# Packed queries and block-diagonal keys in layers 1 and 3, and feed-forward phases with the next up-projection ahead of the down-projection

## The edit

Queries and keys lose the padded slots: a slot of 32 rows now holds `WIDE` = two (layer 1) or four (layer 3) heads, and both layers project two tiles of queries and two of keys per group. ScalarE writes each key tile `WIDE` times into `k_t`, each time scaled by a column that is one on the rows of one head and zero on the others, so that one product of a slot of queries with a block of `k_t` gives the scores of `WIDE` heads side by side. A step still covers eight blocks of 128x128 scores, `EACH` batches of `2 * WIDE` heads. Layer 3 no longer splits queries and keys into high and low parts, and its scores take F32 operands. The context, the values and the attention output have two buffers, VectorE does the work on projected tiles between the masking and the maximum, and the table `when` is new. The feed-forward phase is written out without the loop, with two sets of normalised inputs and gelu outputs, and the down-projection of a group is issued behind the up-projection of the next.

```diff
-    H, DH, SLOT = (16, 16, 32) if first else (32, 8, 32)
+    H, DH = (16, 16) if first else (32, 8)
     KV = 16 if first else 8
-    QT, KTILES = (4, 4) if first else (8, 2)
-    NQD, PG = H // 4, H // 2
+    QT = D // P
+    WIDE = 32 // DH
+    UNIT = 8
+    EACH = UNIT // (2 * WIDE)
...
-        when = {"q1": 0, "k1": 0, "q2": 2, "k2": 2, "q3": 4, "k3": 4, "q0": -2, "k0": -2, "t0": -7, "t1": -7,
-                "v0": 3, "v1": 3, "a0": PG + 5, "a1": PG + 5, "o0": PG + 7, "o1": PG + 7}
-        STATS, RSTD, NORM, ROUND = -10, -9, -8, -3
+        when = {"k1": 0, "q1": 1, "t0": -6, "t1": -5, "k0": -4, "v0": -3, "q0": -2, "v1": -1,
+                "a0": PG + 5, "a1": PG + 6, "o0": PG + 8, "o1": PG + 9}
...
-        when = {f"q{u}": 2 * u - 2 for u in range(QT - 1)}
-        when.update({"q7": 11, "t0": -4, "t1": -4, "k0": -3, "k1": 1, "v0": 3, "a0": PG + 5, "a1": PG + 5,
-                     "o0": PG + 7, "o1": PG + 7})
-        Y_STATS, Y_RSTD, Y_NORM, Y_SCALE, Y_SHIFT = PG + 9, PG + 10, PG + 11, PG + 12, PG + 13
+        when = {"k1": 2, "q1": 4, "k0": -9, "t0": -6, "t1": -5, "q0": -3, "v0": -1,
+                "a0": PG + 5, "a1": PG + 6, "o0": PG + 8, "o1": PG + 9}
+        Y_STATS, Y_RSTD, Y_NORM, Y_SCALE, Y_SHIFT = PG + 10, PG + 11, PG + 12, PG + 13, PG + 14
...
+    def unit(s):
+
+        G, r = divmod(s, PG)
+        if first:
+            return G, r // GROUP, r // 2 % 2 * 2, r % 2
+        return G, r // (2 * GROUP), r // 2 % GROUP, r % 2
...
+        cT = t.sb("cT", [P, 2, GROUP, 2, KT, P], F32R)
...
-        qk = t.sb("qk", [P, QT + KTILES, TOK], F32 if first else F32R)
-        v = t.sb("v", [P, GROUP, KV, 32])
-        s_sb = t.sb("s_sb", [P, RING, 2, TOK])
-        peak = t.sb("peak", [P, RING, 2 * GROUP])
-        probs = t.sb("probs", [P, 8, TOK])
+        q_t = t.sb("q_t", [P, QT, TOK])
+        k_t = t.sb("k_t", [P, QT, GROUP, WIDE, P])
+        v = t.sb("v", [P, 2, GROUP, KV, 32])
...
-                    u, j = (n, 0) if kind == "q" else (QT + n, 1)
-                    bias = cols[:, C_BIAS + u:C_BIAS + u + 1]
-                    at = ready[kind, n, G]
-                    act.wait_ge(q_sum if kind == "q" else k_sum, G * (QT if kind == "q" else KTILES) + n + 1)
-                    if first:
-                        if G > 0:
-                            act.wait_ge(scored, (G - 1) * PG + 2 * n + 2)
-                        act.activation(qk[:, u], ps[:, :], ACT.Identity, bias=bias).then_inc(stacked, 1)
+                    act.wait_ge(q_sum if kind == "q" else k_sum, G * QT + n + 1)
+                    if G > 0:
+                        act.wait_ge(scored, (G - 1) * PG + (n + 1) * (PG // QT))
+                    if kind == "q":
+                        act.activation(q_t[:, n], ps[:, :], ACT.Identity, bias=cols[:, C_Q + n:C_Q + n + 1])\
+                            .then_inc(q_set, 1)
                     else:
-                        if at > 2:
-                            act.wait_ge(stacked, at - 2)
-                        act.activation(top[:, at % 2], ps[:, :], ACT.Identity, bias=bias).then_inc(topped, 1)
-                        act.wait_ge(topped, at)
-                        act.activation(full[:, at % 2], top[:, at % 2].bitcast(F32), ACT.Identity, bias=bias,
-                                       scale=cols[:, C_MASK + j:C_MASK + j + 1]).then_inc(biased, 1)
+                        for i in range(WIDE):
+                            at = C_K + n * WIDE + i
+                            act.activation(k_t[:, n, :, i], ps[:, :].rearrange("p (b k) -> p b k", b=GROUP),
+                                           ACT.Identity, bias=cols[:, at:at + 1],
+                                           scale=cols[:, C_PICK + i:C_PICK + i + 1]).then_inc(k_set, 1)
...
-                elif kind in "qk" and not first:
-                    at = ready[kind, n, G]
-                    dve.wait_ge(biased, at)
-                    dve.tensor_tensor(qk[:, n if kind == "q" else QT + n], ps[:, :], full[:, at % 2], ALU.add)\
-                        .then_inc(stacked, 1)
...
-                    dve.scalar_tensor_tensor(s_sb[:, s % RING], psS[:, :, :], SCALE,
-                                             mask[:, G % 2].rearrange("p (a n) -> p a n", a=1)
-                                             .to_broadcast([P, 2, TOK]), ALU.mult, ALU.add).then_inc(masked, 1)
-                    dve.wait_ge(masked, s + 1)
-                    dve.tensor_reduce(peak[:, s % RING], s_sb[:, s % RING].rearrange("p h (b k) -> p (h b) k", b=GROUP),
-                                      AX.X, ALU.max).then_inc(peaked, 1)
+                    dve.scalar_tensor_tensor(s_sb[:, s % RING].rearrange("p (h e) k -> p h (e k)", e=EACH), psS[:, :, :].rearrange("p i (a n) -> p (i a) n", a=WIDE), SCALE,
+                                             mask[:, G % 2, b * P:(b + EACH) * P].rearrange("p (a n) -> p a n", a=1)
+                                             .to_broadcast([P, 2 * WIDE, EACH * P]), ALU.mult, ALU.add).then_inc(masked, 1)
                 for args in uses_at(s - 1):
                     use(*args)
+                if 0 <= s < UNITS:
+                    dve.wait_ge(masked, s + 1)
+                    dve.tensor_reduce(peak[:, s % RING], s_sb[:, s % RING], AX.X, ALU.max).then_inc(peaked, 1)
...
-                    G, r = divmod(s, PG)
-                    qt, half = divmod(r, 2)
-                    kt = qt if first else qt // 4
-                    pe.wait_ge(stacked, max(ready["q", qt, G], ready["k", kt, G]))
+                if 0 <= s < UNITS:
+                    G, tile, b, half = unit(s)
+                    pe.wait_ge(q_set, G * QT + tile + 1)
+                    pe.wait_ge(k_set, (G * QT + tile + 1) * WIDE)
                     if s >= 1:
                         pe.wait_ge(masked, s)
-                    for b in range(GROUP):
-                        at = slice(b * P, (b + 1) * P)
+                    for e in range(EACH):
+                        at = slice((b + e) * P, (b + e + 1) * P)
                         for i in range(2):
-                            slot = slice((2 * half + i) * SLOT, (2 * half + i + 1) * SLOT)
-                            ins = pe.matmul(psS[:, i, at], qk[slot, qt, at], qk[slot, QT + kt, at],
+                            slot = slice((2 * half + i) * 32, (2 * half + i + 1) * 32)
+                            out = psS[:, i].rearrange("p (a e k) -> p a e k", a=WIDE, e=EACH)
+                            ins = pe.matmul(out[:, :, e], q_t[slot, tile, at], k_t[slot, tile, b + e],
                                             start=True, stop=True)
                     ins.then_inc(scored, 1)
...
-                    for b in range(GROUP):
-                        at = slice(b * P, (b + 1) * P)
-                        for m in range(4):
-                            head = 4 * (n % NQD) + m if first else 4 * (n % NQD // 4) + m
-                            ins = pe.matmul(psO[32 * m:32 * m + 32, at], v[:, b, head, :],
-                                            probs[:, (4 * n + m) % 8, at], start=True, stop=True)
+                    if first:
+                        for e in range(2):
+                            for j in range(2):
+                                for m in range(4):
+                                    at = slice((2 * e + j) * P, (2 * e + j + 1) * P)
+                                    ins = pe.matmul(psO[32 * m:32 * m + 32, at], v[:, G % 2, b + e, 8 * tile + 4 * j + m, :],
+                                                    probs[:, (2 * n + j) % 4, (2 * m + e) * P:(2 * m + e + 1) * P],
+                                                    start=True, stop=True)
+                    else:
+                        for i in range(4):
+                            ins = pe.matmul(psO[32 * i:32 * i + 32, :], v[:, G % 2, b, 4 * tile + i, :],
+                                            probs[:, (2 * n + i // 2) % 4, i % 2 * TOK:(i % 2 + 1) * TOK],
+                                            start=True, stop=True)
                     ins.then_inc(pved, 1)
...
+        hT = [ln.hT, t.sb("hT_odd", [P, 2, KT, TOK], F32R)]
         act_out = t.sb("act_out", [P, 2, TOK])
-        y = t.sb("y", [P, 2, FT, TOK], F32R)
+        y = t.sb("y", [P, 2, 2, FT, TOK], F32R)
...
+                    if n == HALF and g + 1 < NG:
+                        affine(g + 1)
...
+                    if n == 1 and g + 1 < NG:
+                        dve.wait_ge(ln.s_turned, (g + 1) * KT)
                         ln.dve_normalise(dve, g + 1, lambda b: x(g + 1, b))
-                if not last:
-                    ln.dve_lo(dve, g + 1)
-                dve.wait_ge(x_biased, g + 1)
-                for m in range(2):
-                    dve.wait_ge(outp, g * 2 + m + 1)
-                    ins = dve.tensor_tensor(X[:, bass.ds(g * GROUP + 2 * m, 2), :],
-                                            psO[m][:, :].rearrange("p (b d) -> p b d", b=2), xb[:, 2 * m:2 * m + 2],
```

(163 more changed lines are left out.)

130 lines of the change are left out of this document (61 added, 69 removed).

## What the kernel has to compute

```python
# layer 1 (D=256, H=16, HD=16); then a feed-forward part with the tanh gelu
h = layer_norm(x)
q, k, v = h @ q_w + q_b, ctx @ k_w + k_b, ctx @ v_w + v_b
x = x + softmax(mask(q_head @ k_head.T / sqrt(16))) @ v_head @ cproj_w + cproj_b
x = x + gelu(layer_norm(x) @ fc_w + fc_b) @ proj_w + proj_b          # 256 -> 1024 -> 256
# layer 2 (two cross-attentions of 16 heads of 128), then a feed-forward part with the exact gelu
# layer 3 (NH=32, KVH=8, HD=8: four query heads share a key head)
q = x @ Wq + bq;  k = ctx @ Wk + bk;  v = ctx @ Wv + bv
out = softmax(q_head @ k_head.T / sqrt(8) + mask) @ v_head @ Wo + bo
x = layer_norm(out + x) * gamma + beta
```

## Where the time went without the edit

| | |
|---|---|
| median of 3 runs | 2179.26 us (2178.9 to 2185.3) |
| profiled execution: its own time | 2174.59 us |
| profiled execution: span | 2172.5 us |
| TensorE busy | 1943.9 us, 89% |
| VectorE busy | 1143.7 us, 53% |
| ScalarE busy | 1196.2 us, 55% |
| GpSimd busy | 795.7 us, 37% |
| granted TensorE clock, mean | 0.965 |

### Its profile

One profiled execution on the slowest core, in us unless ns is written; L12 is line 12 of the kernel. 1 busy time (PEld: TensorE's weight loads), 2 busy tenths in 40 slices (PEclk: granted clock), 3 DMA queues, 4 the chain that ended last, 5 costly groups with the idle time before them and its releaser, 6 DMA issues. The chain is left out here.

```text
span 2172.5 us, 39437 instructions
## 1 busy us (share of the span) xinstructions
PE 1943.9 (89%) x15104; PEld 1634.7 (75%) x15104; DVE 1143.7 (53%) x2006; ACT 1196.2 (55%) x2511; POOL 795.7 (37%) x613
## 2 busy tenths in 40 slices
PE   6999976988794999999999999999999889788885
PEld 4666655777683888888888888888888768676774
DVE  5999975755651333333334433343433264477875
ACT  4888873433422656566656566666665442355553
POOL 1000003433214454444545445444543121345455
PEclk9999997999896999999999999999999989899998
DMA  2000002000104111212123122112121000100000
GB/s 100 24 23 24 24 18 85 22 20 1 61 0 171 49 69 54 93 68 98 49 78 117 59 88 78 69 69 78 69 78 40 1 33 0 57 17 25 21 11 20
DMA packets 34799, 111.93 MB, mean 52 GB/s; under 512 B 3520, under 2 KB 12736, under 8 KB 30016
## 3 DMA queue, kind: packets, MB, share of 16 engines
q1 hardware_dynamic: 34624, 109.52, 14.5%
HBM read 103.22 MB, written 6.29 MB: 50 GB/s over the span
## 5 line engine op out<-in xcount | busy, mean ns | idle before, releaser
L40 PE MATMUL l_psW<-l_hT,l_w 128*128 128x512 f32 x1056 | 295.8, 416 | 34.8 <-DVE l_attT L864 12.1
L1371 POOL TENSOR_TENSOR l_w<-stage,l_w 128x1024 fp32r<-128x1024 f32 x96 | 228.2, 2379 | 269.0 <-ACT l_w L1410 269.0
L1442 ACT ACTIVATE l_probs<-l_psS,l_peak 128x129 f32<-128x129 f32 x512 | 181.3, 367 | 178.8 <-DVE l_peak L1505 178.2
L756 POOL TENSOR_TENSOR l_s_sb<-l_s_sb,l_peak 128x1024 f32<-128x1024 f32 x96 | 183.3, 1910 | 249.1 <-DVE l_peak L915 249.1
L40 PE MATMUL l_psW<-l_cT,l_w 128*128 128x512 f32 x912 | 243.8, 403 | 2.1 <-DVE l_hT L848 2.1
L40 PEld LDWEIGHTS l_psW<-l_hT,l_w 128*128 128x128 f32 x1056 | 189.1, 192 | 72.9 <-DVE l_attT L864 13.3
L40 PE MATMUL l_psW<-l_w,l_cT 128*128 128x512 f32 (+2 forms) x960 | 234.3, 384 | 0.0
L1388 POOL TENSOR_TENSOR l_probs<-l_probs,l_rden 128x512 f32<-128x512 f32 x128 | 133.7, 1045 | 240.5 <-DVE l_rden L1508 240.2
L40 PE MATMUL l_psW<-l_w,l_attT 128*128 128x256 f32 x1728 | 212.5, 283 | 4.9 <-DVE l_attT L864 3.3
L40 PEld LDWEIGHTS l_psW<-l_w,l_attT 128*128 128x128 f32 x1728 | 210.2, 190 | 8.4 <-DVE l_attT L864 3.7
L40 PEld LDWEIGHTS l_psW<-l_cT,l_w 128*128 128x128 f32 x912 | 175.5, 193 | 45.2 <-DVE l_hT L848 3.1
(11 more groups left out here) (152 smaller groups left out, 3687.5 us busy)
## 6 DMA issues: line engine op xcount, KB each, us to landing
stage<-in_l_qkv SPq DMA_DIRECT2D x32, 1536.0 KB, 6.3
l_cT<-ctxT SPq DMA_DIRECT2D x16, 1024.0 KB, 5.9
l_raw_o<-in_l_o SPq DMA_DIRECT2D x32, 512.0 KB, 3.4
ctxT<-l_cT SPq DMA_DIRECT2D x16, 256.0 KB, 2.0
stage<-in_m_w SPq DMA_DIRECT2D x4, 1024.0 KB, 6.6
l_c_raw<-in_ctx SPq DMA_DIRECT2D x16, 128.0 KB, 2.4
l_vb<-in_l_vrows SPq DMA_DIRECT2D x8, 256.0 KB, 5.9
out<-l_y SPq DMA_DIRECT2D x4, 512.0 KB, 2.9
```

Source lines behind the costliest of these rows:

```text
L40: ins = pe.matmul(out, lhs(a), rhs(b), start=first and n == 0, stop=last and n == len(terms) - 1)
L756: pool.tensor_tensor(sc, sc, peak[:, s % RING].rearrange("p (n a) -> p n a", a=1) .to_broadcast([P, 2 * GROUP, P]), ALU.subtract).then_inc ...
L1371: pool.tensor_tensor(w[:, p, 1, at], src, w[:, p, 0, at].bitcast(F32), ALU.subtract).then_inc(w_lo, 1)
L1442: ins = act.activation(probs[:, s % 2, b], psS[:, b, 0:KEYS], ACT.Exp, bias=peak[:, s % 2, b:b + 1], accum_out=den[:, s % 2, b:b + 1])
```

## A guess before measuring

It took TensorE as busiest in layers 1 and 3, with VectorE becoming layer 3's limit after the change. Savings of 33 + 27 + 6 + 5 = 71 us took 2179 to 2108 us, range 2070 to 2148.

## On the chip

Change in run time: -3.7%.

The changed kernel takes 2098.47 us (2097.15 to 2099.01, four runs) against 2179.08 us of the kernel before in the same comparison: a ratio of 0.963, 95% interval 0.96 to 0.9661, 81 us faster.

A forecast was written before the change was run, and what follows sets the result against it.

The forecast's parts named there:

- the two large terms, layers 1 and 3: Stages of layers 1 and 3: removed projection work and bank waits were to save 33 us and 27 us.
- the narrower weights: At the two stage starts: narrower weights were to save 5 us.
- Layer 1, forecast 33: Layer 1: fewer query and key tiles and half the idle time for bank turnovers were to save about 33 us.
- removed matmuls: Layer 1: four of eight query and key tiles per group go, 23 us of TensorE, all on the path.
- half of the bank waits: Layer 1: with half the bank turnovers gone, half of TensorE's idle time goes, 13 us over 32 steps.
- Layer 3, forecast 27: Layer 3: 34 us of TensorE and 27 us of VectorE removed, 19 us charged for scores, 27 us counted.
- VectorE becomes the limit: Layer 3: VectorE keeps 2.4 us per step of masking and maximum, so it limits and only 27 us are counted.
- the 19 that were charged: Layer 3: scores lose the rounded operands; wider but slower products cost 0.3 us in 64 steps, 19 us.
- Feed-forward, forecast 6: Feed-forward: 15 us of waits before down-projections go, 9 given back for normalising mid up-projection, 6 us net.
- The way to the slower side: F32 scores at quarter speed, ScalarE key copies holding both banks: 96 us more, ending at 2204 us; chance of slower 0.05.

## Looking back

### Why the prediction was right

The forecast was 2108 us between 2070 and 2148, the time 2098.5. Direction and range held, and the two large terms, layers 1 and 3, were the right ones. Some reasons were not, and part of the fit is luck: in this pair of profiles the feed-forward phases gave 7 us more than forecast and the narrower weights 8 us less, which cancel.

**Main cause.** More than half of the gain, 43.2 of 77.6 us between the two profiles, is layer 1. One run separates two parts of it. With VectorE's old order in both layers and the old table of steps in layer 1 put back in the changed kernel, layer 1's stage took 193.9 us, between 177.4 changed and 220.6 before. Between the first and the last scores TensorE's idle time was back, 18.5 us against 20.2 before and 6.7 changed, while its busy time was not: 131.7 us against 156.9 and 127.7. So 16.5 us of the stage are the schedule, which lets TensorE wait less for VectorE to free a bank, and 26.7 us are there without it. That these 26.7 us are the missing tiles is read from the rows: the matmuls of queries and keys fell from 54.2 to 24.4 us, and the wider scores took 37.0 us where the narrow ones took 37.1. The double buffers were not tested by themselves. Layer 3 gave 22.5 us and the feed-forward phases 13.0; the rest of the program moved by 1.1 us against it.

**Layer 1, forecast 33, measured 43.** The forecast added 23 us of removed matmuls to half of the bank waits, 13 us; these make 36, and it wrote 33. Both mechanisms are there. TensorE's idle time between first and last scores fell by 13.5 us, near the 13 priced: the waits ahead of the query projections went from 18.8 to 0.5 us, and scores now wait 5.0 us for VectorE's mask instead of 0.5. But half as many hand-overs of banks did not do it alone: with the tiles gone and the old order and table the idle time was 18.5 us, 11.0 of it ahead of the query projections, waits for the attention output and the residual, which the new table sets apart. The forecast did not price that table. The mis-sized term is the removed matmuls: 96 of them were priced at 0.237 us each, as in a long run of the feed-forward phase, and the rows lost 29.8 us, 0.31 us each. Two runs that move this work alone do not give its price, because the clock moved with it: issuing every query and key tile twice in the changed kernel put back 13.5 us while the clock between first and last scores rose from 0.96 to 1.00, and halving the matmuls of the old one took off 11 us while it fell from 0.96 to 0.88.

**Layer 3, forecast 27, measured 22.5 (27.3 between first and last scores).** The size held, in part by luck, and the step "VectorE becomes the limit" did not. Between first and last scores VectorE is now busy for 186.9 of 239.3 us and TensorE for 226.4, and when the queries and keys of layer 3 were rounded, so that a score product is one pass and not two, that stretch fell by 26.8 us with VectorE's work unchanged. The F32 scores cost 34 us, not the 19 that were charged, and ate most of the 41 us saved on projections, where 34 were forecast. What gained is the idle time, 36 us before and 13 after. On the kernel before, removing VectorE's combination of high and low parts alone took 1.6 us off the stretch and halving the projections alone 1.0, both together 23.3; by medians the kernel gained 6.3, 14.1 and 42.6 us (half of the projections is out of layer 1 too). Each limit hid part of what the other is worth, and the change removes both. The granted clock fell in all three runs, from 0.97 to 0.92, 0.90 and 0.91, so how much of the hiding is the clock stays open. The new table is needed as well: with VectorE's old order the kernel took 2104.18 us, and with the old table in layer 3 besides 2118.35.

**Feed-forward, forecast 6, measured 13.0 in this pair of profiles.** The 1.9 us waits went, and new waits for the normalised inputs came, as said. Not foreseen: behind such a wait TensorE's clock may drop, and the following 96 matmuls then take 13.03 us and not 11.4. In the kernel before, filling the wait with useless matmuls gave 11.5 us each time. This part varies: the same wait was followed by the slow form seven times in eight in one execution and three in eight in another. In four profiled executions of kernels with the old feed-forward phases the two phases together took 237.5 to 243.8 us, in six with the new ones 230.8 to 233.3, so the gain is 4 to 13 us, and 13.0 is its upper end. Filling the waits with matmuls shortened the two phases by 11.0 us in the profile, yet the kernel as a whole was no faster (ratio 0.9994): 7.2 us went into other stages, at a lower clock in layers 1 and 3. Why they got longer stays open.

**Narrower weights, forecast 5 us gained, measured 3 lost.** Layer 1's first scores come 22.3 us after the weight copy instead of 23.6; layer 3's 21.8 instead of 17.3; both lie inside the stages of layers 1 and 3 above. In layer 3 keys are now projected first, and TensorE waits 9.1 us for the context transfer (total us, times, longest). Behind it, ahead of the first scores, it waits 2.1 us for ScalarE's key copies and spends 3.1 us on the values:

```profile
PE l_psW L40 <- DMA l_cT<-ctxT: 9.1, 1, 9.1
```

**The way to the slower side** (F32 scores at a quarter of the speed, key copies holding the banks) did not come: the score products of layer 3 take 76.6 us between first and last scores and 33.5 us in one pass, a little less than half of the speed, and TensorE waited 2.1 us in all for ScalarE's key copies in layer 3. On the rate, the Trainium skill's "Perfetto Trace Analysis", section Engine Utilization, halves TensorE's output rate for what it calls FP32_LOW_HIGH; the factor is near that of these rows, 2.3, though the trace does not name the mode.

### What to carry to other kernels

A group's waits are not what its removal is worth: with two limits side by side either removal alone may give next to nothing (1.6 and 1.0 us here, 23.3 together), so price the pair, and look for the idle time that is left. A change that takes work from TensorE but leaves its waits can lose part of the gain to a lower granted clock, as halving the projections did (0.96 to 0.88 and 0.97 to 0.90); look at the schedule of shared banks as well as at the work. A small expected term, such as a wait of 1.9 us ahead of a long run of matmuls, can be worth almost twice its length, since the 96 matmuls behind it took up to 1.6 us longer, and differently in each execution.

### What the runs showed of the hardware

TensorE's granted clock around the first down-projection of the kernel before, after a wait of 1.89 us (columns as above): it is at 1.00, the level of 2.4 GHz, up to the end of the wait, at 0.50, the level of 1.2 GHz, from 572 to 574 us although matmuls run back to back, and at 1.00 again from 576.

```profile
568.00:570.10 2.10, 0.24 (x3) 0.00 (x0) 2.00 (x4) 2.06 (x4) 0.00 (x0) 1.00 0.00 0
570.10:572.00 1.90, 1.87 (x12) 1.87 (x13) 1.29 (x2) 1.88 (x3) 0.00 (x0) 0.77 0.00 0
572.00:574.00 2.00, 2.00 (x12) 2.00 (x11) 0.00 (x0) 0.41 (x1) 0.00 (x0) 0.50 0.04 8
574.00:576.00 2.00, 2.00 (x16) 2.00 (x16) 0.00 (x0) 0.00 (x0) 0.00 (x0) 0.87 0.00 0
576.00:579.00 3.00, 3.00 (x28) 3.00 (x27) 0.69 (x1) 0.00 (x0) 0.00 (x0) 1.00 0.00 0
```

With the wait filled by seven matmuls it stays at 1.00 through the down-projection:

```profile
573.00:584.40 11.40, 11.39 (x96) 11.39 (x97) 1.99 (x3) 2.28 (x3) 0.00 (x0) 1.00 0.01 1
```

The slow form, 13.0 us, followed this wait seven times in eight in this execution, and three times in eight in an execution of another kernel with the same feed-forward phases. The Trainium skill, "TensorE: Matmul & The Clock Gate", Part 1, says that the gate has two states, of which activity releases the upper, and that where the change falls varies from run to run of one kernel; the two levels agree with these rows, and the scatter here, of whether the clock falls behind one and the same wait, is of that kind.
